# The reset gate's tanh ahead of two copies in odd iterations, and the head's weights formed and split on other engines

## The edit

In odd iterations `gates` is parted: the tanh of the reset gate, then `v_first(ahead, 2)`, then the tanh of the update gate and of the new state. `v_second(ahead, 2)` follows `message_out` on DVE. The point at infinity (`v_infinite`, `v_first(., 3)`, `v_second(., 3)`) is formed in the even iteration that uses it, between `adj_diagonal` and `conv_sum(q, 1)`, and its low part after `xn_second`. `v_second(ahead, 1)` comes ahead of `xn_second`.
In the head a wave is turned by real float32 products with the identity, the first of them with `start`. A product of the negated identity with `w_hi` is added to the bank, and ACT copies what is left to `w_lo`, in place of DVE's subtraction. DVE forms the tap sums for the points at 1 and 2, ACT and POOL those at 0.5; the waves come in another order and use other banks. PE's order in iteration 0 changes in the same manner (waves 6 to 9 with their `subtract_first`), which is left out below.

```diff
@@ -56,10 +56,10 @@
         return 2 * a + 1
 
 
-    W16 = 8
-    FIRST = {minus(0): 0, plus(0): 4, minus(1): 12, plus(1): 16, minus(2): 20, plus(2): 24, INF: 28}
+    W16 = 4
+    FIRST = {minus(0): 0, plus(0): 8, minus(1): 12, plus(1): 16, minus(2): 20, plus(2): 24, INF: 28}
     FROM_CONV, FROM_NMP, FROM_X = range(3)
-    GATE = {FROM_X: 9, FROM_NMP: 32, FROM_CONV: 35}
+    GATE = {FROM_X: 5, FROM_NMP: 32, FROM_CONV: 35}
     GATE_R, GATE_Z, GATE_N = range(3)
     BLOCKS = 38
...
@@ -151,8 +152,7 @@
         hidden = sb("hidden", [P, 2, T])
 
         u_nat = [tile[:, k, :].rearrange("o (i g) -> o i g", g=4) for tile in (hidden, expd, amask) for k in range(2)]
-        pool_even, pool_odd, tap_even, tap_odd = (tile[:, k, :].rearrange("o (i g) -> o i g", g=4)
-                                                  for tile in adjT for k in range(2))
+        tap_parts = [[tile[:, k, :].rearrange("o (i g) -> o i g", g=4) for k in range(2)] for tile in adjT]
...
+
+        quarter2, quarter3, half_even, half_odd, odd_halved = (
+            tile[:].rearrange("o (i g) -> o i g", g=4) for tile in (r_t, z_t, d, n_t, u))
...
-        WAVES = [(CV, 0, 4), (GZ, 4, 4), (GR, 8, 4), (GNH, 12, 4), (GZ, 16, 4), (GR, 20, 4), (GZ, 24, 4),
-                 (GR, 28, 4), (A1, 32, 3), (GR, 35, 3)]
+        WAVES = [(CV, 0, 4), (GNH, 4, 4), (GR, 8, 4), (GZ, 12, 4), (GR, 16, 4), (GZ, 20, 4), (GR, 24, 4),
+                 (A1, 28, 4), (GR, 32, 3), (A1, 35, 3)]
...
+            pool.wait_ge(ident_ready, 1)
+            pool.tensor_scalar(neg_ident[:], ident[:], -1.0, 0.0, ALU.mult, ALU.add).then_inc(ident_ready, 1)
...
 
-
-            taps = conv2_nat[:, :, 0:16].rearrange("o i (g b) -> o i g b", b=4)
-            pool.wait_ge(conv2_loaded, 16)
-            pool.tensor_tensor(pool_even, taps[:, :, :, 0], taps[:, :, :, 2], ALU.add).then_inc(pool_taps, 1)
-            pool.tensor_tensor(pool_odd, taps[:, :, :, 1], taps[:, :, :, 3], ALU.add).then_inc(pool_taps, 1)
-            pool.wait_ge(pool_taps, 2)
-            pool.tensor_tensor(u_nat[minus(0)], pool_even, pool_odd, ALU.subtract).then_inc(unit_ready, 1)
             pool.wait_ge(bn_var, 1)
             pool.tensor_tensor(bn_r[:], bn_t[:], minus_half[:, 0:2], ALU.pow).then_inc(bn_rsqrt, 1)
-            pool.tensor_tensor(u_nat[plus(0)], pool_even, pool_odd, ALU.add).then_inc(unit_ready, 1)
-
+
+            taps = conv2_nat[:, :, 0:16].rearrange("o i (g b) -> o i g b", b=4)
+            pool.wait_ge(quarters, 1)
+            pool.tensor_tensor(half_odd, taps[:, :, :, 1], quarter3, ALU.add).then_inc(half_terms, 1)
+            pool.tensor_tensor(half_even, taps[:, :, :, 0], quarter2, ALU.add).then_inc(half_terms, 1)
...
+            pool.wait_ge(half_terms, 2)
+            pool.wait_ge(half_scaled, 1)
+            pool.tensor_tensor(u_nat[minus(2)], half_even, odd_halved, ALU.subtract).then_inc(half_ready, 1)
+            pool.tensor_tensor(u_nat[plus(2)], half_even, odd_halved, ALU.add).then_inc(half_ready, 1)
...
-            def gates(i):
+            def reset_gate(i):
                 act.wait_ge(r_done, i + 1)
                 act.activation(r_t[:], ps[:, GR, :], ACT.Tanh, bias=b_rs[:], scale=0.5).then_inc(r_tanh, 1)
+
+            def update_gate(i):
                 act.wait_ge(z_done, i + 1)
                 act.activation(z_t[:], ps[:, GZ, :], ACT.Tanh, bias=b_zs[:], scale=-0.5).then_inc(z_tanh, 1)
                 act.wait_ge(w_ready, i + 1)
...
+            def copy_rest(n):
+                bank, first, blocks = WAVES[n]
+                act.wait_ge(w_rest, n + 1)
+                act.activation(w_lo[:, first:first + blocks, :], ps[:, bank, 0:blocks * P], ACT.Copy)\
+                    .then_inc(w_split, 1)
+
+            taps = conv2_nat[:, :, 0:16].rearrange("o i (g b) -> o i g b", b=4)
+            act.wait_ge(conv2_loaded, 16)
+            act.activation(quarter3, taps[:, :, :, 3], ACT.Copy, scale=0.25)
+            act.activation(quarter2, taps[:, :, :, 2], ACT.Copy, scale=0.25).then_inc(quarters, 1)
...
+            act.wait_ge(half_terms, 1)
+            act.activation(odd_halved, half_odd, ACT.Copy, scale=0.5).then_inc(half_scaled, 1)
...
                 if i == 0:
+                    copy_rest(6)
                     v_first(0, 2)
                 if even:
                     copy_minus(q, 2)
@@ -721,27 +749,33 @@
                     conv_first(i)
                 if i >= 1:
                     ln1_apply(i, i)
+                if i == 0:
+                    gate_hidden(i)
+                    copy_wave(7)
                 adj_off_diagonal(i)
-                if i == 0:
-                    v_first(0, 3)
                 if head(i) is not None:
                     first_conv_out(head(i))
                 if i == 0:
-                    copy_wave(7)
                     copy_wave(8)
+                    copy_rest(7)
+                    copy_rest(8)
+                    copy_wave(9)
                 if ahead is not None:
                     v_first(ahead, 1)
                     xn_first(i)
                     gate_hidden(i)
                 else:
-                    gate_hidden(i)
+                    if i >= 1:
+                        gate_hidden(i)
                     xn_first(i)
+                if i == 0:
+                    copy_rest(9)
+                if even:
+                    v_first(q, 3)
                 if i >= 2:
                     ln2_apply(i - 2, i)
                 if 1 <= i < PAIRS - 1:
                     agg_first(i)
-                if i == 0:
-                    copy_wave(9)
                 if head(i) is not None:
                     shift_x(head(i))
                 if even:
@@ -752,11 +786,12 @@
                     v_first(q + 1, 0)
                 if ahead is not None:
                     copy_minus(ahead, 1)
+                if i == 0:
+                    act.wait_ge(setup_done, 1)
+                reset_gate(i)
+                if ahead is not None:
                     v_first(ahead, 2)
-                    v_first(ahead, 3)
-                if i == 0:
-                    act.wait_ge(setup_done, 1)
-                gates(i)
+                update_gate(i)
...
-            def split_wave(n):
-                bank, first, blocks = WAVES[n]
-                dve.wait_ge(w_hi_ready, n + 1)
-                dve.tensor_tensor(w_lo[:, first:first + blocks, :], ps[:, bank, 0:blocks * P],
-                                  w_hi[:, first:first + blocks, :].bitcast(F32), ALU.subtract).then_inc(w_split, 1)
-
             def weight_parts(a):
 
                 alpha = ALPHAS[a]
                 taps = conv2_nat[:, :, 0:16].rearrange("o i (g b) -> o i g b", b=4)
-                dve.scalar_tensor_tensor(tap_even, taps[:, :, :, 2], alpha ** 2, taps[:, :, :, 0],
+                dve.scalar_tensor_tensor(tap_parts[a][0], taps[:, :, :, 2], alpha ** 2, taps[:, :, :, 0],
                                          ALU.mult, ALU.add)
-                dve.scalar_tensor_tensor(tap_odd, taps[:, :, :, 3], alpha ** 2, taps[:, :, :, 1],
+                dve.scalar_tensor_tensor(tap_parts[a][1], taps[:, :, :, 3], alpha ** 2, taps[:, :, :, 1],
                                          ALU.mult, ALU.add).then_inc(tap_terms, 1)
 
-            def weights_at(a):
-                dve.wait_ge(tap_terms, a)
-                dve.scalar_tensor_tensor(u_nat[minus(a)], tap_odd, -ALPHAS[a], tap_even,
-                                         ALU.mult, ALU.add).then_inc(u_ready, 1)
-                dve.scalar_tensor_tensor(u_nat[plus(a)], tap_odd, ALPHAS[a], tap_even,
+            def weights_at(v):
+                a = v // 2
+                even, odd = tap_parts[a]
+                dve.wait_ge(tap_terms, a + 1)
+                dve.scalar_tensor_tensor(u_nat[v], odd, ALPHAS[a] if v == plus(a) else -ALPHAS[a], even,
                                          ALU.mult, ALU.add).then_inc(u_ready, 1)
...
@@ -989,15 +1018,16 @@
 
 
             dve.wait_ge(conv2_loaded, 16)
-            weight_parts(1)
+            weight_parts(0)
             dve.wait_ge(conv1_hi_ready, 1)
             dve.tensor_tensor(conv1_lo[:], ps[:, GZ, 0:P], conv1_hi[:].bitcast(F32), ALU.subtract)\
                 .then_inc(conv1_split, 1)
-            weights_at(1)
+            weights_at(minus(0))
             split_x(0)
             dve.wait_ge(cols_ready, 1)
             bn = cols[:, 0:8].rearrange("c (n k) -> c n k", n=2)
             dve.tensor_scalar(bn_t[:], bn[:, :, 0], BN_EPS, None, ALU.add).then_inc(bn_var, 1)
+            weights_at(plus(0))
             dve.wait_ge(bn_rsqrt, 1)
             dve.tensor_tensor(bn_scale[:], bn[:, :, 1], bn_r[:], ALU.mult).then_inc(bn_scaled, 1)
             dve.wait_ge(bn_scaled, 1)
@@ -1005,24 +1035,20 @@
             dve.wait_ge(bn_mean, 1)
             dve.tensor_tensor(bn_shift[:], bn[:, :, 2], bn_t[:], ALU.subtract).then_inc(bn_ready, 1)
             split_x(1)
-            split_wave(0)
+            weight_parts(1)
             v_unit_first(0)
```

(158 more changed lines are left out.)

## The computation

```python
# first layer: convolution, message passing, and a GRU cell over both
h = relu(bn1(conv1d(xc, conv1_w)))                  # xc: x with features ahead of nodes
h = bn2(conv1d(h, conv2_w, pad=8))                  # 17 taps, 128 -> 128 channels
x_conv = relu(h + xc)
s = x @ w_se.T + b_se
A = exp(-(|s_n|^2 + |s_m|^2 - 2 s_n s_m))           # 256 x 256 per graph
x_nmp = A @ relu(x @ w_msg.T + b_msg)
gi = concat(x_conv, x_nmp) @ w_ih.T + b_ih;  gh = x @ w_hh.T + b_hh
r, z = sigmoid(gi_r + gh_r), sigmoid(gi_z + gh_z)
n = tanh(gi_n + r * gh_n)
x = layernorm(x + (1 - z) * n + z * x)
# second layer: GIN
h = relu(((1 + eps) * x + adj @ x) @ W1 + b1)
out = layernorm(x + h @ W2 + b2)
```

## Baseline

| | |
|---|---|
| median of 3 runs | 475.83 us (472.82 to 476.18) |
| profiled execution | 472.43 us |
| its span | 470.6 us |
| mean granted TensorE clock over the span | 0.965 of full |
| PE busy | 413.3 us (88%) |
| DVE busy | 341.1 us (72%) |
| ACT busy | 265.7 us (56%) |
| POOL busy | 127.5 us (27%) |
| PE busy from 15 to 60 us | 35.4 of 45 us |
| PE busy from 90 to 440 us | 331.9 of 350 us |

### One profiled run, no edit

The page is one execution under the profiler, slowest core; times in us unless marked ns, Lnnn a source line. Parts: engine busy times, 40 slices in busy tenths (PEclk is TensorE's granted clock), DMA queues, the critical chain, the costliest instruction groups (busy, mean ns, idle before and its releaser), DMA issues.

```text
span 470.6 us, 7189 instructions
## 1 busy us (share of the span) xinstructions
PE 413.3 (88%) x2464; PEld 363.6 (77%) x2464; DVE 341.1 (72%) x732; ACT 265.7 (56%) x504; POOL 127.5 (27%) x317
## 2 busy tenths in 40 slices
PE   2686778999998999989998999899998998897962
PEld 1576757888977988978978897798897887886742
DVE  4658576779677977788866967797778876665354
ACT  3263336557674767556665767476755655554533
POOL 8314003132231414050504123141405050412133
PEclk9988889999999999999998999999999999898897
DMA  7500200102020202020200102010101010000001
GB/s 210 181 22 2 68 1 22 46 22 68 15 77 2 67 24 68 24 67 24 70 22 24 68 10 81 1 46 22 46 24 45 24 45 24 1 24 0 24 0 45
DMA packets 14921, 19.47 MB, mean 41 GB/s; under 512 B 1011, under 2 KB 10630, under 8 KB 14758
## 3 DMA queue, kind: packets, MB, share of 16 engines
q1 hardware_dynamic: 14590, 17.77, 11.5%
q10 hardware_dynamic: 168, 1.12, 0.7%
q0 software_dynamic: 128, 0.13, 0.4%
HBM read 14.82 MB, written 4.19 MB: 40 GB/s over the span
## 4 chain that ended last, share of the span: by engine, by line
PE 49%; DVE 26%; ACT 14%; issue 6%; POOL 3%; DMA 1%; DVEq 0%; POOLq 0%; ACTq 0%
PE ps L1141 8%; PE ps L1143 8%; PE ps L1142 8%; PE ps L1343 6%; DVE ev L839 3%; PE ps L1400 3%; POOL d L518 2%; PE ps L1299 2%; ACT late L662 2%; PE ps L1310 2%; ACT v_hi L601 2%; DVE yc L883 2%; PE ps L1360 2%; PE ps L1269 2%; DVE v_t L819 2%
## 5 line engine op out<-in xcount | busy, mean ns | idle before, releaser
L1141 PE MATMUL ps<-v_hi,w_hi 128*128 128x256 f32 x272 | 84.8, 312 | 10.3 <-DVE v_lo L855 9.9
L518 POOL TENSOR_TENSOR d<-xT,n_t 128x512 f32<-128x512 f32 x15 | 19.2, 1282 | 231.9 <-ACT n_t L633 231.9
L1142 PE MATMUL ps<-v_lo,w_hi 128*128 128x256 f32 x272 | 79.8, 293 | 0.0
L1143 PE MATMUL ps<-v_hi,w_lo 128*128 128x256 f32 x272 | 79.8, 293 | 0.0
L1141 PEld LDWEIGHTS ps<-v_hi,w_hi 128*128 128x128 f32 x272 | 53.8, 198 | 14.8 <-DVE v_lo L855 8.2
L1142 PEld LDWEIGHTS ps<-v_lo,w_hi 128*128 128x128 f32 x272 | 53.8, 198 | 0.5
L1143 PEld LDWEIGHTS ps<-v_hi,w_lo 128*128 128x128 f32 x272 | 53.8, 198 | 0.0
L883 DVE SCALAR_TENSOR_TENSOR yc<-m_pm,ls,yc 128x512 f32<-128x512 f32 x48 | 39.2, 860 | 0.0
L601 ACT ACTIVATE v_hi<-v_t 128x552 fp32r<-128x552 f32 (+1 forms) x32 | 19.4, 607 | 29.7 <-DVE v_t L821 15.3
L855 DVE TENSOR_TENSOR v_lo<-v_t,v_hi 128x552 fp32r<-128x552 f32 (+1 forms) x32 | 21.1, 659 | 18.9 <-ACT v_hi L601 18.9
L582 ACT ACTIVATE expd<-ps 128x1024 f32<-128x1024 f32 x16 | 16.4, 1025 | 31.6 <-PE ps L1299 31.6
(11 more groups left out here) (179 smaller groups left out, 1090.8 us busy)
## 6 DMA issues: line engine op xcount, KB each, us to landing
adj_nat<-in_adj_dram SPq DMA_DIRECT2D x16, 512.0 KB, 3.2
x_nat<-in_x_dram SPq DMA_DIRECT2D x16, 256.0 KB, 2.6
out_dram<-late SPq DMA_DIRECT2D x15, 256.0 KB, 2.1
late<-in_L_gnn_conv_w_dram ACTq DMA_DIRECT2D x1, 1088.0 KB, 5.6
ih_nat<-in_L_gnn_w_ih_dram SPq DMA_DIRECT2D x1, 384.0 KB, 9.8
gin<-in_L_gnn_W_dram SPq DMA_DIRECT2D x2, 128.0 KB, 7.1
out_dram<-late SPq DMA_DIRECT2D x2, 128.0 KB, 1.7
hh_nat<-in_L_gnn_w_hh_dram SPq DMA_DIRECT2D x1, 192.0 KB, 9.1
```

What stands on the lines that cost most here:

```text
L518: pool.tensor_tensor(d[:], xT[i % T_RING][:], n_t[:], ALU.subtract).then_inc(d_ready, 1)
L1141: pe.matmul(dst, w_hi[:, block_, :], moving_hi, start=start, stop=False)
L1142: pe.matmul(dst, w_hi[:, block_, :], moving_lo, start=False, stop=False)
L1143: return pe.matmul(dst, w_lo[:, block_, :], moving_hi, start=False, stop=stop)
```

## Forecast, written ahead of the run

The prediction took PE as nearly always busy between 60 and 440 us, waiting mostly for yT (13.5 us) and v_lo (5.0 us). Steady part 5 us gained, head unchanged: 475.8 less 5, about 471 us, range 464 to 477 us.

## Measured

Run time went up by 0.58%.

The changed kernel takes 477.71 us (median of 20 runs, 475.33 to 479.56), the kernel before 474.94 us in runs of the same job (20 runs, 472.73 to 477.5). The ratio is 1.0058, with a 95% interval of 1.004 to 1.0077: slower by about 2.8 us. The profiled execution took 477.46 us, its span is 475.7 us.

A forecast was written before the change was run, and what follows sets the result against it.

The forecast's parts named there:

- The sum: Whole kernel: 475.8 us less 5 us, about 471 us, from 464 to 477 us in 8 of 10 cases.
- steady part: Between 60 and 440 us: removing PE's waits for yT and v_lo, less a new wait, gains about 5 us.
- PE stood idle for about 10 us of the head, so this fits where it waited: Head: PE's added work fits into about 10 us of its idle time, so the head stays unchanged.
- the added work: PE in the head: 38 blocks by real products add up to 7 us, ten negated products some 3 us.
- the price of a block: Head: a block by a real product costs PE about 0.46 us, as message products do, against 0.26 us for a transpose.
- DVE's 6.5 us less work: Head: DVE loses ten subtractions of up to 0.69 us, about 6.5 us.
- The seven waits go, some 10 us: Odd iterations: the reset gate's tanh starts some 1.9 us earlier, so PE's seven waits for yT, some 10 us, go.
- most of it turns into a wait before the product at infinity: Even iterations: most of the yT gain becomes a PE wait before that product, 1.0 to 1.7 us each time.
- Taking v_lo ahead removes most of the other 5.0 us: Steady part: forming v_lo ahead of xn_lo removes most of PE's 5.0 us of waits for v_lo.
- The other side: PE's added 10 us in the head isn't hidden, infinity's wait eats the steady gain: about 481 us; chance 0.10 for over 1% slower.

## Afterwards

### Why the prediction was wrong

The main cause of the measured outcome, 477.7 us against 474.9 (ratio 1.0058, 1.004 to 1.0077), is in the head: a block of the convolution's weights is turned by a real float32 product whose stationary operand has a step of 4 (or 17) elements. Such a block cost about 0.44 us of PE (1.78 us for four at 18.97 us, granted clock 1.00), one with neighbouring elements 0.20 to 0.22 us, and the ten waves took 15.4 us of PE where the transposes took 6.8. Two runs show it; neither forms the right weights, and both are read for their time alone. With transposes put back and all else of the change kept the kernel took 467.8 us, 1.6% under the kernel before. With the products kept and the step taken away it took 470.1 us, 0.9% under it. The products with their step lose more than the rest of the new head gains.

**The sum, 471 us (464 to 477), had the wrong direction.** It was made of a steady part (5 us gained) and a head (unchanged). The steady part gained 0.3 us and the head lost 4.0.

**"PE stood idle for about 10 us of the head, so this fits where it waited": this step failed.** The size of the added work was about right: 7 us for the real products and 3 us for the negated ones were forecast, 8.6 us (15.4 less 6.8) and 4.7 us of busy time were measured, and all of PE's busy time grew by 10.8 us. But PE's waits from 14 to 82 us only fell from about 14 us (leaving out the one of 3.4 us that ended at 13.86) to 13.8 us. PE's idle time there isn't all free room: PE turns x and the weights, ACT copies them, DVE takes the low parts, and PE waits for what came out of its own turning. Work put before such a loop delays the loop and moves the wait along. Two such waits in the timeline of PE after:

```profile
30.26 0.50 PE L1238 MATMUL ps<-w_hi,neg_ident 128*128 128x512 f32 x1 [2.28 <-ACT w_hi L680]
...
52.03 0.55 PE L1158 MATMUL ps<-v_hi,w_hi 128*128 128x256 f32 x1 [3.59 <-DVE v_lo L884]
```

Before the second of them, PE's wave ended at 46.9 us; ACT had the copy of that wave and five other operations to do before it came to v_hi at 50.43 us, which v_lo needs, and the wait has the same length, 3.6 us, in the kernels with transposes or without the step, only 6 to 7 us earlier. In the chain of work that ended last, followed from 14 to 62 us, the waves' real products have the largest share, 22.3%.

That the whole loss is in the head was shown from both sides: with the new head and the old steady order the kernel took 477.4 us (ratio 1.0059), with the old head and the new steady order 474.1 us (ratio 1.001, 0.9981 to 1.0039).

**That the price of a block came out near, 0.46 us forecast and 0.44 measured, was luck.** It was read from message products with neighbouring elements, in a stretch where they ran slow: eight of their records took 2.13 us at 19.83 us in the kernel before, and take 1.17 us at 17.96 in the changed kernel. At that rate a block would cost under 0.3 us. The step, which the prediction didn't look at, made up the difference.

**What the prediction left out is that the new head also gains.** It named DVE's 6.5 us less work and gave it no share. The first convolution of the second pair started on PE at 15.37 us, where it started at 16.91, and the wait of 3.1 us for the weights at the point 0.5 went. By the exponential of iteration 1 on ACT (at 78.1 us before, 82.1 after) the new head with transposes is at 73.7 us, 4.4 us ahead, and at 76.0 us, 2.1 ahead, where the negated products are cut short as well. That the one with less work is later has its cause in DVE: two of its passes fell beside POOL's work there and took 4.11 us in place of 1.33. In the changed kernel they took 3.46 us, so of the 8.4 us between 73.7 and 82.1 some 2 us may be this collision and not PE's work.

**How much of the added work PE's waits do take in depends on its amount.** With products without the step the waves take 4.1 us more of PE than with transposes (9.5 and 5.4), and the exponential of iteration 1 comes 0.7 us later. With the step they take 5.9 us more again (15.4), and it comes 7.8 us later, of which some 2 us may be DVE's passes. So "it fits where it waited" holds for about the first 4 us in this head and not for the rest. Part of the reason may be that the kernels with real products ran fast earlier: a product of the first convolution took 0.40 us in them at 15.7 us, and still 0.63 us in the kernel before at 17.93 us and in the one with transposes put back at 17.05 us, all at a granted clock of 1.00. What ends the slow stretch was not tried.

**"The seven waits go, some 10 us" and "most of it turns into a wait before the product at infinity": right, in size too.** PE's wait for yT fell from 13.5 to 3.9 us, and seven waits of up to 1.2 us before the product at infinity came, 7.7 us together. The tanh started 1.9 us earlier, as forecast, but the turning of y came only 1.4 us earlier: of the chain between them, `d` on POOL grew from 1.29 to 1.81 us, since the low part that was moved behind the messages now runs on DVE beside it. With the two passes over the infinite point's signal cut from 276 to 16 columns that wait before the product at infinity fell to 1.7 us and the kernel took 470.9 us, 6.9 us less.

**"Taking v_lo ahead removes most of the other 5.0 us. The steady part gains about 5 us": the second half failed.** That wait did go, but PE then came 0.6 us too early to the second layer's product, six times, 3.7 us in all. Its operand h_lo waits for h_hi on ACT, which stands there behind four copies of the output. So 18.5 us of waits (13.5 and 5.0, from 60 to 440 us) became 15.3 us (3.9, 7.7 and 3.7), and from iteration 1 to 15 the gain was 0.3 us (353.8 and 353.5 us).

**The other side was named, but with the wrong weights.** The strongest way to slower was that the head's 10 us can't be hidden and the steady gain is eaten, 481 us, with a chance of 0.10 for slower by over 1%. (By its own terms it adds up to 485.8 us; 481 leaves the steady gain in.) Both of its halves happened for the most part: most of the added work wasn't hidden and the steady gain was eaten. What kept the time under 481 us is the head's own gain of 2 to 4 us, which neither the sum nor this way had. At 0.6% the outcome stays within 1%, yet outside the range, whose upper end was 477.

**Of the price of a real product the Trainium skill gives only part.** The page TensorE: Matmul & The Clock Gate, section LDWEIGHTS (loading the stationary operand), gives a load by its number of columns, 128/1.2 or 107 ns here, and names no step. The contiguous blocks agree: 0.22 us a block in two passes (0.67 us for three of hh_nat) is 0.11 us a pass. The blocks with a step do not: at the same 128 columns a pass took 0.22 us (1.78 us for eight). The measurement decides: on this path the step costs as well. With the page's figure the 38 blocks would take 8.1 us (an estimate, 76 passes of 107 ns) in place of 15.4, and the kernel without the step, at 9.5 us of waves, comes near it.

**What stays open.** By the exponential of iteration 1 the head lost 4.0 us, by the medians the kernel lost 2.8 us. Most runs of the changed kernel show a mean granted clock of 0.969 or 0.970, and those took 477.4 to 478.3 us. The kernel before was more often at 0.962 and below, in 19 of 29 runs of it; its seven runs at 0.969 or 0.970 took 470.8 to 473.7 us. At like clocks the difference is thus 4 to 5 us, and the changed kernel had the higher clock more often; why was not tried. The stretch from the last exponential to the end, with the same code in all kernels, also goes with the clock: 38.1 to 38.7 us where the granted clock after 440 us was 0.91 or 0.86, 40.0 to 40.7 us where it was 0.82 or 0.83.

### What to carry to other kernels

Before idle time of an engine is used as room for new work, ask what ends each wait: where the engine waits for the result of a loop that it starts itself, added work delays the loop and the wait stays; only a part of the idle time is room (here about 4 of 10 us). A wait removed in a pipeline whose other engines are nearly as busy is a gain only up to the next wait, so read the slack of the following two or three operands before a sum is made of it. When a DVE pass is moved, look at what POOL does at its new place: here the move made POOL's operation on the chain 0.5 us longer. And when a transpose is turned into a real float32 product, price it from a product with the same layout of its stationary operand, or make that operand contiguous first.

### What the runs showed of the hardware

A float32 product of a 128 x 128 stationary operand with the identity has two records and two weight loads. At the full granted clock a block took 0.22 us with neighbouring elements and 0.44 us with a step of 4 elements; in the first wave, at 11.8 us, where all of PE's products were slow, 0.47 and 0.49 us. Transposes show little of such a price: in the kernel with transposes put back, waves of four blocks with a step of 4 took 0.40 us, 0.10 us a block, and three blocks of ih_nat without a step 0.24 us, 0.08 us a block. So the same exchange of a transpose for a real product costs a factor of about 2.5 on a contiguous operand and of over 4 on one with a step.

DVE and POOL slowed each other. The weights at the points minus and plus 2 took 3.46 us on DVE while POOL formed those at 0.5, from the timeline after:

```profile
22.38 1.76 POOL L510 TENSOR_TENSOR amask<-d,u 128x512 f32<-128x512 f32 x1
22.92 3.46 DVE L837 SCALAR_TENSOR_TENSOR expd<-adjT 128x512 f32<-128x512 f32 x2
24.09 1.73 POOL L511 TENSOR_TENSOR amask<-d,u 128x512 f32<-128x512 f32 x1
```

Two such passes took 0.69 and 0.72 us on DVE before where POOL wasn't forming weights, and 1.66 and 1.75 us, before as well, where it was. In the steady part POOL's `d` took 1.81 us beside DVE's `v_lo` and 1.29 us without it. The page SBUF — State Buffer of the Trainium skill, section Who interferes with whom, has an operation of DVE with two SBUF inputs and one of GpSimd that reads SBUF contend, since they share a read interface; the trace agrees with that. No run keeps the two engines apart, so what the collision costs the changed kernel is open. Its price can be read between two of the runs with transposes put back: where the passes took 4.11 us in place of 1.33, PE waited 1.98 us for x_lo and started the first convolution of the third pair 2.2 us later.
